# A recommendation tower on one core: first loads on one queue, lookups copied tile by tile, one gram bank, and one-hots compared with row numbers in PSUM

**Profile.** One profiled execution on the slowest core, in us unless ns is written; L12 is line 12 of the kernel. 1 busy time (PEld: TensorE's weight loads), 2 busy tenths in 40 slices (PEclk: granted clock), 3 DMA queues, 4 the chain that ended last, 5 costly groups with the idle time before them and its releaser, 6 DMA issues. The chain is left out here.

```text
span 384.8 us, 14666 instructions
## 1 busy us (share of the span) xinstructions
PE 334.2 (87%) x6320; PEld 314.8 (82%) x6320; DVE 289.5 (75%) x1157; ACT 149.8 (39%) x257; POOL 264.0 (69%) x263
## 2 busy tenths in 40 slices
PE   0297747989998999899998989899998999899777
PEld 0276646888998999799998989899998999899666
DVE  5499973999479966899479947897589957981441
ACT  2256125252433435243524434443426243344422
POOL 5777777777877787777777787778777777760000
PEclk9999886999999999999999999999999999999989
DMA  4956444242124322233224322333224322220000
GB/s 116 341 181 178 124 123 127 53 99 66 49 58 80 82 66 57 71 92 85 52 70 94 71 53 57 79 85 64 53 71 99 80 56 56 66 55 5 3 0 3
DMA packets 25440, 31.00 MB, mean 81 GB/s; under 512 B 7744, under 2 KB 19520, under 8 KB 25376
## 3 DMA queue, kind: packets, MB, share of 16 engines
q0 software_dynamic: 8192, 16.79, 16.9%
q1 hardware_dynamic: 14224, 11.10, 11.3%
q10 hardware_dynamic: 2960, 2.17, 2.1%
HBM read 30.03 MB, written 0.01 MB: 78 GB/s over the span
## 5 line engine op out<-in xcount | busy, mean ns | idle before, releaser
L334 POOL DMA_INDIRECT rows<-in_tbl,idx x256 | 263.3, 1028 | 79.9 <-issue 76.8
L522 DVE TENSOR_SCALAR onehot<-ids_bc,row_no 128x256 fp32r<-128x256 int16 x640 | 195.5, 378 | 15.0 <-PE tr_ps L360 12.3
L360 PE MATMUL tr_ps<-onehot,table_hi 128*128 128x256 f32 x640 | 163.2, 294 | 24.9 <-DVE table_lo L491 19.0
L360 PE MATMUL tr_ps<-onehot,table_lo 128*128 128x256 f32 x640 | 156.7, 284 | 0.0
L360 PEld LDWEIGHTS tr_ps<-onehot,table_hi 128*128 128x128 f32 x640 | 123.3, 193 | 28.9 <-issue 19.4
L360 PEld LDWEIGHTS tr_ps<-onehot,table_lo 128*128 128x128 f32 x640 | 123.5, 193 | 0.0
L596 ACT ACTIVATE vecs<-tr_ps 128x512 f32<-128x512 f32 (+1 forms) x80 | 68.9, 876 | 82.0 <-PE tr_ps L360 71.9
L596 ACT ACTIVATE work<-gram_ps 128x208 f32<-128x208 f32 x64 | 34.6, 541 | 85.9 <-PE gram_ps L385 81.5
L385 PE MATMUL gram_ps<-vecs 128*26 128x26 f32 x4096 | 53.9, 192 | 8.5 <-issue 6.0
L385 PEld LDWEIGHTS gram_ps<-vecs 128*26 128x26 f32 x4096 | 44.5, 104 | 20.1 <-issue 6.9
L537 DVE STREAM_TRANSPOSE work<-work 128x32 f32<-128x32 f32 x416 | 52.6, 192 | 10.6 <-issue 5.4
(11 more groups left out here) (55 smaller groups left out, 247.3 us busy)
## 6 DMA issues: line engine op xcount, KB each, us to landing
work<-in_lookup_tbl SPq DMA_DIRECT2D x8, 512.0 KB, 5.5
rows<-in_tbl,idx POOLq DMA_INDIRECT x256
ids_bc<-in_lookup_ids SPq DMA_DIRECT2D x7, 384.0 KB
ids_bc<-in_lookup_ids SPq DMA_DIRECT2D x7, 256.0 KB
dense_next<-in_x_cols SPq DMA_DIRECT2D x8, 128.0 KB
raw_w<-in_lookup_tbl SPq DMA_DIRECT2D x2, 512.0 KB, 9.6
raw_w<-in_w_rows ACTq DMA_DIRECT2D x3, 256.0 KB, 4.8
ids_bc<-in_lookup_ids ACTq DMA_DIRECT2D x2, 256.0 KB
```

What stands on the lines that cost most here:

```text
L334: pool.indirect_dma_start(out=rows[s][:, f, :], out_offset=None, in_=tables[IN_SLOT[f]][:, :], in_offset=bass.IndirectOffsetOnAxis(ap=idx[ ...
L360: last = nc.tensor.matmul(tr_ps[n % 2][:, t, 0:NCOL], part[:, 2 * p + t, d * KD + k, :], onehot[:, step % RING, k, t, :], start=first_k an ...
L522: made = nc.vector.tensor_scalar(onehot[:, step % RING, k, t, :], ids_bc[:, 2 * p + t, :], row_no[:, d * KD + k:d * KD + k + 1], None, ALU ...
```

**Starting point.**

| | before |
|---|---|
| median of 3 runs | 385.65 us (385.33 to 385.74) |
| profiled execution: time, span | 386.55 us, 384.8 us |
| TensorE (PE) busy | 334.2 us, 87% |
| VectorE (DVE) busy | 289.5 us, 75% |
| GpSimd (POOL) busy | 264.0 us, 69% |
| ScalarE (ACT) busy | 149.8 us, 39% |
| one-hot compares, VectorE | 195.5 us, 640 instructions of 128x256 |
| indirect gathers, GpSimd | 263.3 us, 256 instructions |
| copies of looked-up and gathered vectors, ScalarE | 68.9 us, 80 instructions |
| packets of DMA under 512 B | 7744 of 25440 |
| mean granted TensorE clock | 0.978 |

**Task.**

```python
# 2048 samples, 26 tables of 1000 to 125000 rows x 128, fp32
e = stack([tbl_f[ids[:, f]] for f in range(26)], axis=1)      # 2048 x 26 x 128
c = concatenate([e, dense[:, None, :]], axis=1)               # 2048 x 27 x 128
z = einsum('bfd,bgd->bfg', c, c)[:, triu_i, triu_j]           # 351 products a sample
h = relu(concatenate([z, dense], axis=1) @ W_top1 + b_top1)   # 479 -> 512
h = relu(h @ W_top2 + b_top2)                                 # 512 -> 256
y = h @ W_top3                                                # 256 -> 1
```

**Modification.** The first ids, index lists and tables are loaded from one queue (SyncE's), with the ids laid out so that those of a chunk are contiguous; the second bias and the third layer's weights are laid out one row a partition and loaded behind the other weights. In FILL and FIRST some steps change places. The two lookups made for the next chunk are copied out a tile at a time, and the third layer stands behind the last gram piece of a round. The gram products have one PSUM bank and not two; the free bank holds the row numbers, and a one-hot step is one `tensor_tensor` of 128x1024 and not four `tensor_scalar` of 128x256. A gather waits for its own unit's transposes, not for the last unit of its tile. Some waits at the start are moved to the steps that need them.

```diff
-        gram_ps = [ps(f"gram_ps{b}", [P, BANK]) for b in range(2)]
+        gram_ps = ps("gram_ps", [P, BANK])
+        row_no = ps("row_no", [P, KT])
...
         AHEAD = []
         for r in range(GR):
-            AHEAD += look_up(r // 2, r % 2, 1) + grams_of(1, r) + (layer3s + of(0, "dense parts") if r == 1 else [])
-        AHEAD += looked_up(0, 1) + looked_up(1, 1)
+            AHEAD += look_up(r // 2, r % 2, 1)
+            AHEAD += of(1, "first tile looked up", [r // 2]) if r % 2 else []
+            AHEAD += (of(1, "second tile looked up", [0]) if r == GR - 1 else []) + grams_of(1, r)
+        AHEAD += layer3s + of(1, "second tile looked up", [1]) + of(0, "dense parts")
...
         FILL = (onehots(0, 2) + split(0, 2) + onehots(2, RING) + split(2, 4)
-                + of(0, "dense vector") + of(0, "dense parts") + both(0) + split(4, 6) + both(1) + rows_of(0, 0)
+                + both(0) + split(4, 6) + of(0, "dense vector") + of(0, "dense parts") + both(1) + rows_of(0, 0)
                 + split(6, 8) + both(2) + rows_of(0, 1) + split(8, 10) + fetch(0, 1) + both(3) + both(4))
-        FIRST = (FILL + grams_of(0, 0) + weights(0) + grams_of(0, 1) + weights(1) + fetch(2, 3) + grams_of(0, 2)
-                 + rows_of(1, 0) + grams_of(0, 3) + weights(2) + weights(3) + fetch(4, 5)
-                 + between(rows_of(1, 1) + weights(4) + weights(5) + rows_of(1, 2), samples_of(0, 0))
-                 + [step for step in AHEAD if step[0] >= 0 and step[1] != "dense parts"] + samples_of(0, 1))
+        FIRST = (FILL + rows_of(1, 0) + grams_of(0, 0) + grams_of(0, 1) + weights(0) + weights(1) + fetch(2, 3)
+                 + rows_of(1, 1) + grams_of(0, 2) + grams_of(0, 3) + samples_of(0, 0) + rows_of(1, 2)
+                 + weights(2) + weights(3) + fetch(4, 5)
+                 + [step for step in AHEAD if step[0] >= 0 and step[1] != "dense parts"]
+                 + weights(4) + weights(5) + samples_of(0, 1))
...
         def ids_of(a, b, chunk):
-            return lookup_ids[a:b, bass.ds(chunk * NCOL, NCOL)].unsqueeze(0).to_broadcast([P, b - a, NCOL])
+            return lookup_ids[chunk, a * NCOL:b * NCOL].unsqueeze(0).to_broadcast([P, (b - a) * NCOL])
...
             load_idx(0, 0)
+            load_first_ids(0, 2, ids_bc_first)
             load_table(0)
+            load_table(1)
             load_idx(1, 0)
-            load_table(1)
+            load_table(2)
+            load_first_ids(2, 6, ids_bc_loaded[0])
+            load_table(3)
+            load_first_ids(6, NL, ids_bc_loaded[1])
             load_dense(0)
...
             def gather_tile(i, s, first=False):
-                if not first:
-                    pool.wait_ge(tr_ready, transposed(s, i))
                 pool.wait_ge(idx_loaded[s], 16 * (i + 1))
                 pool.sem_inc(pool_gate)
                 for u, unit in enumerate(UNITS[s]):
+                    if not first:
+                        pool.wait_ge(tr_ready, transposed(s, u, i))
+                        pool.sem_inc(pool_gate)
...
-                pe.wait_ge(gram_evac[n % 2], GRS // 2 * i + n // 2 + 1)
+                pe.wait_ge(gram_evac, GRS * i + n + 1)
...
-                for k, t in product(range(KD), range(2)):
-                    made = nc.vector.tensor_scalar(onehot[:, step % RING, k, t, :], ids_bc[:, 2 * p + t, :],
-                                                   row_no[:, d * KD + k:d * KD + k + 1], None, ALU.is_equal)
-                made.then_inc(onehot_made, 1)
+                nc.vector.tensor_tensor(
+                    onehot[:, step % RING].rearrange("p k t n -> p k (t n)"),
+                    ids_bc[:, 2 * p:2 * p + 2, :].rearrange("p t n -> p (t n)").unsqueeze(1).to_broadcast(
+                        [P, KD, 2 * NCOL]),
+                    row_no[:, d * KD:(d + 1) * KD].unsqueeze(2).to_broadcast([P, KD, 2 * NCOL]),
+                    ALU.is_equal).then_inc(onehot_made, 1)
...
+            def evac_tile_lookup(i, p, s):
+                n = TR_USE["looked up", p]
+                act.wait_ge(tr_ready, TRS * i + n + 1)
+                if s == TILES_PER_CHUNK - 1:
+                    act.wait_ge(gram_ready, GRS * i)
+                at = len(GATHERED) + 2 * p
+                here = slice(s * P, (s + 1) * P)
+                done = copy(vecs[:, here, at:at + 2], tr_ps[n % 2][:, :, here].rearrange("p t n -> p n t"))
+                if s == TILES_PER_CHUNK - 1:
+                    done.then_inc(tr_evac, 1)
...
-            for a, b, loaded in ((0, 2, ids_bc_first), (2, 6, ids_bc_loaded[0]), (6, NL, ids_bc_loaded[1])):
-                act.dma_start(ids_bc[:, a:b, :], ids_of(a, b, 0)).then_inc(loaded, 16)
-            with nc.allow_non_contiguous_dma(reason="biases and W_top3 one value per partition"):
-                act.dma_start(w3_sb[:], w3.rearrange("(c p) o -> p (c o)", p=P)).then_inc(weights_loaded, 16)
-                act.dma_start(b2_sb[:], b2.rearrange("(c p) -> p c", p=P)).then_inc(weights_loaded, 16)
```

More of the change, by code:

```diff
@@ L88, in dlrm_tower @@
         row_no_i = sb("row_no_i", [P, KT], I32)
-        row_no = sb("row_no", [P, KT])
         ids_bc = sb("ids_bc", [P, NL, NCOL], I16)
@@ L151, in dlrm_tower @@
         gram_ready = sem("gram_ready")
-        gram_evac = [sem(f"gram_evac{b}") for b in range(2)]
+        gram_evac = sem("gram_evac")
         tower_ready = sem("tower_ready")
@@ L225, in dlrm_tower @@
         assert [at for ahead in (1, 0) for chunk, *at in ROUND
-                if chunk == ahead and at[0] in ("looked up", "rows")] == [list(at) for at in TR_USE]
+                if chunk == ahead and at[0] in ("looked up", "rows")] == [
+                    list(at) for at in TR_USE if at not in (("looked up", 0), ("looked up", 1))]
         assert len(TR_USE) == TRS and TRS % 2 == 0
@@ L233, in dlrm_tower @@
         USES = AT_3 + 1
-        assert USES % 2 == 0 and GRS % 2 == 0
+        assert USES % 2 == 0
         w1_sizes = [size for _, size, _ in PAIR_STEPS] + [D]
@@ L244, in dlrm_tower, with transposed @@
                      w2[2 * c * P:(2 * c + 2) * P, :].rearrange("(c p) h -> p c h", c=2)) for c in range(2)]
-        def transposed(s, chunks):
-            return TRS * (chunks - 1) + TR_USE["rows", s, len(UNITS[s]) - 1] + 1
+        def transposed(s, u, chunks):
+            return TRS * (chunks - 1) + TR_USE["rows", s, u] + 1
         HALVES = [(0, 6), (6, NL)]
         def ids_of(a, b, chunk):
-            return lookup_ids[a:b, bass.ds(chunk * NCOL, NCOL)].unsqueeze(0).to_broadcast([P, b - a, NCOL])
+            return lookup_ids[chunk, a * NCOL:b * NCOL].unsqueeze(0).to_broadcast([P, (b - a) * NCOL])
         block = ctx.enter_context(nc.Block())
@@ L261, in load_ids_bc @@
                 a, b = HALVES[h]
-                sp.dma_start(ids_bc[:, a:b, :], ids_of(a, b, chunk)).then_inc(ids_bc_loaded[h], 16)
+                sp.dma_start(ids_bc[:, a:b, :].rearrange("p t n -> p (t n)"), ids_of(a, b, chunk)).then_inc(ids_bc_loaded[h], 16)
             def load_next_ids_bc(h, i):
@@ L293, in load_table, with load_first_ids @@
                     raw_loaded[n % RAWS], 16)
+            def load_first_ids(a, b, loaded):
+                sp.dma_start(ids_bc[:, a:b, :].rearrange("p t n -> p (t n)"), ids_of(a, b, 0)).then_inc(loaded, 16)
             load_idx(0, 0)
+            load_first_ids(0, 2, ids_bc_first)
             load_table(0)
+            load_table(1)
             load_idx(1, 0)
-            load_table(1)
+            load_table(2)
+            load_first_ids(2, 6, ids_bc_loaded[0])
+            load_table(3)
+            load_first_ids(6, NL, ids_bc_loaded[1])
             load_dense(0)
-            for n in range(2, NL):
+            for n in range(RAWS, NL):
                 load_table(n)
@@ L379, in gram_products @@
                 n = s * GR + r
-                pe.wait_ge(gram_evac[n % 2], GRS // 2 * i + n // 2 + 1)
-                out = gram_ps[n % 2][:, 0:GRAM_Q * FIELDS].rearrange("p (k f) -> p k f", k=GRAM_Q)
+                pe.wait_ge(gram_evac, GRS * i + n + 1)
+                out = gram_ps[:, 0:GRAM_Q * FIELDS].rearrange("p (k f) -> p k f", k=GRAM_Q)
                 for k, j in product(range(GRAM_Q), range(PER_MM)):
@@ L419, in layer1 @@
                 if m == 0:
+                    if i == 0:
+                        pe.wait_ge(raw_w_split, N_P + 1)
                     pe.wait_ge(dense_ready, i + 2)
@@ L432, in layer2 @@
                 if m == 0:
+                    if i == 0:
+                        pe.wait_ge(raw_w_split, len(WEIGHTS))
                     tower_evacuated(i, AT_2)
@@ L459, in layer3 @@
                 if s == 0:
+                    if i == 0:
+                        pe.wait_ge(weights_loaded, 16 * 2)
                     tower_evacuated(i, AT_3)
@@ L478, in take_round @@
                             stages[stage](i + chunk, *at)
-            pe.wait_ge(pads_ready, 5)
+            pe.wait_ge(pads_ready, 4)
             take_round(0, [0, 1], first=True, steps=FIRST)
```

(43 more changed lines are left out.)

**Effect.** Change in run time: -2.5%.

The changed kernel took 375.6 us (median of 4 runs, 374.32 to 377.3), the kernel before 385.49 us on the same chip: a ratio of 0.9747, with a 95% interval of 0.9713 to 0.9781, or 9.8 us less. The profiled execution took 377.3 us, the longest of the four, at a span of 374.8 us and is compared with the span of 384.8 us. One of the experiments (the round's end as before) has a profile 6 us above its other runs; only its single rounds are read.

A forecast was written before the change was run, and what follows sets the result against it. TensorE was taken to pace the steady rounds and VectorE the fill, with gathers setting a floor of about 374 us. Terms -4 + 1 - 6 + 1.5 = -7.5 us gave 378 us, range 372.5 to 384.5 us.

The forecast's parts named there:

- floor: Whole kernel: gathers let the last transposes come at most 11 us earlier, so about 374 us at best.
- The start of TensorE: Fill: ids in large pieces and single-value loads behind the weights save 4 us, nearly all reaching the fill's end.
- Adjacent gram pieces with one bank cost 1 us in the first round: First round: one bank makes adjacent gram pieces wait for a copy of about 0.55 us plus handshakes each, +1 us.
- A step of one-hots costs what it did: VectorE: one instruction of 1024 elements, like a subtraction of 1.22 us, costs the same as four compares, 1.24 us a step.
- A half copy and the third layer save 1 us a round: Steady rounds: TensorE's wait before the first transpose falls from 1.4 to 0.4 us a round, 6 us less in all.
- The single gram bank costs 1.5 us in the last round: Last round: only three matmuls stand between gram pieces, so the single bank costs about 1.5 us.
- Gathers slowed by the long compare: Way to the slower side: long compare slows GpSimd's descriptor writing, gathers 8% slower, kernel 398 us; chance of slower 0.09.

**Why the prediction was right in its sum and wrong in its parts.**

The kernel took 375.6 us where 378 was forecast, 9.8 us less than before, and the last transposes came 11.1 us earlier, as much as the gathers were said to allow. That floor was none: the last gather itself started 16.4 us earlier. The terms were -4 for the fill, +1 for adjacent gram pieces, -6 for the rounds and +1.5 for the last one. The fill gave far more and the rounds far less, and the two misses cancelled: the sum was met by luck.

**The main cause.** The gain lies before the first steady round, which starts 10.9 us earlier (73.39 for 84.33 us in the profiles); the six steady rounds together gave 0.9 us. Of the 10.9 us, 7.1 are there when the last lookup of the fill, the steps ahead of the first gram piece, starts (37.41 for 44.53 us), and two parts of the change, each undone alone in the changed kernel, hold 6.8 of them. With the first loads as before this lookup starts 5.2 us later, and the kernel takes 379.0 us, 3.6 us more (here and below by the ratios to runs of the kernel before on the same chip). With four short compares, their row numbers in SBUF, for the single one it starts 1.6 us later, and the kernel takes 382.1 us, 6.2 us more. The other 3.8 us, behind the fill, are not explained, and a single profile cannot settle them: two kernels with the same steps up to the first steady round reach it at 73.39 and 70.90 us. The order of the first steps is one candidate: undone alone it moves the first steady round back by 2.4 us but the second by only 0.2 us, and the kernel takes 376.8 us, with an interval that overlaps the changed kernel's. That a gather waits for its own unit's transposes was not undone.

**The start of TensorE: right mechanism, undersized.** I took 4 us of ScalarE's 6.2 us of idle time before the second table; TensorE starts 5.4 us earlier. That nearly all of it reaches the end of the fill was right: with the loads put back, TensorE starts 5.2 us later, and so does the fill's last lookup. What the forecast left out is that the first round behind it gives part of this back: 3.3 us are left at the first steady round.

**"Adjacent gram pieces with one bank cost 1 us in the first round": not isolated.** In the changed kernel TensorE waits 6.0 us in the first round for the copy that frees the only bank, in four waits of 0.4 to 2.4 us, and never in a later round. The forecast had a copy of 0.55 us with its handshakes each time. But all waits before gram pieces together are 8.0 us after and 8.5 us before, so the profiles show no net loss; no run has the second bank again.

**"A step of one-hots costs what it did": wrong.** I set one instruction of 1024 elements equal to four of 256 because a subtraction of that size took 1.22 us. But that was a duration, and back-to-back instructions overlap: four steps in a row take 4.61 us after and took 4.94 us before, 1.15 for 1.24 us a step. This 0.08 us counts wherever VectorE paces: with four short compares put back, the kernel took 382.1 us, 6.2 us more, and the traces have 1.7 us of it before the first steady round and 0.8 us in each of the six. That price belongs to the changed kernel. With the round's end as before, a later round of the changed kernel takes 42.0 to 42.2 us as a rule, against 42.07 us in the kernel before, so there the new compare shows no gain. By this it is the new end of the round that puts the compare on the path of the steady rounds; that is argued, as no run has the old end and the old compares with the rest of the change.

**"A half copy and the third layer save 1 us a round": the step that failed.** The wait went as forecast, from 8.6 us to nearly nothing, and the last gram piece with its wait fell from 2.19 to 0.91 us. But I asked only what TensorE waits for, not what would wait next. The same edit moved the split of the dense inputs to the round's end, behind ScalarE's copies; VectorE idles 1.33 us for it, begins the pair transposes late, and the one-hot ring runs dry in the fifth lookup (4.94 for 4.15 us). A round fell by 0.16 and not 1 us. Two runs show it: with the whole end of the round as before the time stays (374.5 us), and with only that split put back to its old place it falls to 371.2 us, a round taking 41.58 and not 42.08 us. Between these two kernels, which ran on the same chip, only the tile-by-tile copy and the third layer's place differ, and they are worth 3.2 us: with the split left where it was, about half of the 6 us would have come.

**"The single gram bank costs 1.5 us in the last round": oversized.** The four gram pieces with their dense products take 6.12 us after and 5.90 us before, 0.2 us. The profiled last round is 1.9 us longer, but for other reasons: 0.6 us in its fifth lookup (4.49 for 3.86 us), and a lower granted clock of TensorE, which lies between its levels of 1.2 and 2.4 GHz: a mean of 0.73 and 0.84 in the last two slices of 10 us against 0.86 and 0.97. With the split of the dense inputs put back, the same stretch takes 46.7 and not 48.9 us, at a granted clock of 0.96 and not 0.91.

**Gathers slowed by the long compare: a real danger, put aside by the PSUM operand.** I gave this 398 us as the way to the other side without saying on what it hangs. With nothing changed but the row numbers' place, SBUF for PSUM, the kernel took 435.5 us and 48.9 us a round: 32 of 55 gathers beside compares took over 1.2 us, mostly 1.97 for 0.94 us, and none of 85 with the row numbers in PSUM. The trace of the kernel before could have said so. Its subtractions that split the tables and the weights have both inputs in SBUF, and five gathers beside such subtractions took 1.93 to 2.05 us there. This gather started 0.1 us behind the subtraction at 15.10 us:

```profile
15.21 1.93 POOL L334 DMA_INDIRECT rows<-in_tbl,idx  x1 [0.30 <-issue]
```

The Trainium skill, on its page "SBUF — State Buffer", section "Who interferes with whom", says that a VectorE instruction with two SBUF inputs contends with a GpSimd instruction that reads SBUF, and one with at most one SBUF input outside the two-port modes does not. The two runs agree on both halves if the gather's index column is that read, which no run shows: 435.5 us with two SBUF inputs, 375.6 us with one. The same section infers that `tensor_tensor` leaves the writing of descriptors alone; here a gather as a whole took 1.97 us beside one, and the measurement decides, though which part of the gather was held is open.

**What to carry to other kernels.**

When an edit takes a wait off the pacing engine, look at the next engine over the following stretch: here TensorE won 1.3 us a round and lost 0.8 to 1.0 us of it again because one small step was queued behind three ScalarE copies and delayed the producer of the ring. Move the step whose output is wanted late to where its engine has slack, not to the end of the list. And while GpSimd issues gathers, give a long two-input VectorE instruction one operand in PSUM where it fits: a tile of 128x8 in a PSUM bank was worth 60 us. A gather already slowed beside an instruction of the same kind, in the trace of before, is the sign to look for.

**What the runs showed of the hardware.**

- A gather issued beside back-to-back `tensor_tensor` with both inputs in SBUF takes 1.97 us and not 0.94 us in about half of the cases (32 of 55 take over 1.2 us), and seven gathers took 3.5 to 5.7 us; VectorE's own instructions lose nothing (1219 and 1214 ns in the median).
- Four gathers took 4.7 us beside trains of short compares with SBUF row numbers; 98 others beside such compares did not. In the kernel before, VectorE's and GpSimd's timelines have these two lines side by side:

```profile
93.78 4.28 DVE L522 TENSOR_SCALAR onehot<-ids_bc,row_no 128x256 fp32r<-128x256 int16 x16
```

```profile
94.19 4.69 POOL L334 DMA_INDIRECT rows<-in_tbl,idx  x1 [0.30 <-issue]
```

  The gather ends 0.8 us after the train does. All four stand at the same place of a round, and none of the changed kernel is like this. With the four short compares put back alone none did either, so a train of compares does not suffice; what else it needs is open. They seem to cost nothing here: the last gather starts 13.9 us before the last transposes, and TensorE nowhere waits for gathered rows in that trace.
- Compares of 128x1024 show 1214 ns each but follow each other every 1.13 us (four of them and the next instruction start at 16.50 and 21.02 us): a chain's cost is read from the timeline of a train, not from the mean duration.
